# Stage one of a four-layer kernel: two issuers for the shift rows, and the expert weights loaded behind the last keys

**Trace summary.** One profiled execution on the slowest core, in us unless ns is written; L12 is line 12 of the kernel. 1 busy time (PEld: TensorE's weight loads), 2 busy tenths in 40 slices (PEclk: granted clock), 3 DMA queues, 4 the chain that ended last, 5 costly groups with the idle time before them and its releaser, 6 DMA issues. The chain is left out here.

```text
span 448.3 us, 8797 instructions; the slowest of 8 cores (440.4 to 448.3 us)
## 1 busy us (share of the span) xinstructions
PE 410.0 (91%) x3260; PEld 290.9 (65%) x3260; DVE 310.1 (69%) x712; ACT 262.2 (58%) x488; POOL 134.8 (30%) x192
## 2 busy tenths in 40 slices
PE   8999999999799999976999997999979998879995
PEld 8446455454445554335788886799757987658984
DVE  5467678998779997005655765677988565998544
ACT  3555677777567787953535532455557752489532
POOL 4549836427031100005200001100756201973010
PEclk9999999999879999985899998699969999999999
DMA  4322655234330300006860000000000000000000
GB/s 106 103 47 65 95 75 127 53 98 95 62 74 7 71 2 2 2 1 170 221 177 1 1 1 1 1 0 2 2 0 1 0 2 2 0 1 0 3 1 23
DMA packets 19163, 19.01 MB, mean 42 GB/s; under 512 B 11159, under 2 KB 16328, under 8 KB 19122
## 3 DMA queue, kind: packets, MB, share of 16 engines
q1 hardware_dynamic: 15410, 12.06, 10.4%
q0 software_dynamic: 3712, 6.41, 8.0%
HBM read 11.84 MB, written 0.79 MB: 28 GB/s over the span
## 5 line engine op out<-in xcount | busy, mean ns | idle before, releaser
L912 DVE TENSOR_REDUCE a1m_maxima<-a1m_side 128x1 f32<-128x512 f32 (+1 forms) x208 | 126.4, 665 | 23.2 <-PE a1m_side L680 22.6
L854 ACT ACTIVATE a1m_probs<-a1m_score 128x1024 f32<-128x1024 f32 (+1 forms) x104 | 106.3, 1025 | 32.5 <-PE a1m_score L743 31.9
L680 PE MATMUL a1m_side<-a_k,a_q 64*128 64x512 f32 (+1 forms) x256 | 76.0, 413 | 2.7 <-DMA a_k<-a_k_lo 2.6
L743 PE MATMUL a1m_score<-a_q,a_k 64*128 64x256 f32 (+1 forms) x416 | 74.3, 313 | 0.9 <-DMA a_q<-a1m_shift_rows 0.6
L680 PEld LDWEIGHTS a1m_side<-a_k,a_q 64*128 64x128 f32 x256 | 39.4, 187 | 45.0 <-issue 21.1
L774 PE MATMUL a1m_o<-a1m_probs,a_v 128*9 128x256 f32 (+1 forms) x832 | 65.6, 387 | 2.8 <-ACT a1m_oT L861 1.5
L743 PEld LDWEIGHTS a1m_score<-a_q,a_k 64*128 64x128 f32 (+1 forms) x416 | 47.3, 185 | 8.9 <-issue 7.1
L2033 ACT ACTIVATE arena<-e_score,e_bias_s,e_inverse_s 128x128 f32<-128x128 f32 (+1 forms) x64 | 30.1, 491 | 6.8 <-DVE e_bias_s L2175 6.7
L341 POOL DMA_DIRECT2D a_k<-a_k_hi x28 | 14.4, 520 | 60.6 <-ACT a1m_shift_rows L829 55.2
L1748 POOL TENSOR_TENSOR e_inverse_s<-e_norms_s,t_minus_half 128x8 f32<-128x8 f32 x16 | 26.6, 1669 | 14.6 <-DVE e_norms_s L2151 14.1
L1743 POOL TENSOR_TENSOR e_rstd_s<-e_var_s,t_minus_half 128x2 f32<-128x2 f32 x8 | 5.6, 700 | 80.0 <-DVE e_var_s L2065 79.8
(11 more groups left out here) (318 smaller groups left out, 874.9 us busy)
## 6 DMA issues: line engine op xcount, KB each, us to landing
arena<-in_L_ffn_W_dram POOLq DMA_DIRECT2D x16, 128.0 KB, 4.5
m_wqkv<-in_L_ffn_wqkv_dram SPq DMA_DIRECT2D x2, 768.0 KB
a_k<-a_k_hi SPq DMA_DIRECT2D x28, 50.0 KB
a_k<-a_k_hi POOLq DMA_DIRECT2D x28, 50.0 KB, 2.5
a_k<-a_k_lo POOLq DMA_DIRECT2D x28, 50.0 KB, 3.5
a_k<-a_k_lo SPq DMA_DIRECT2D x28, 50.0 KB
m_w<-in_L_ffn_W_dram SPq DMA_DIRECT2D x1, 1364.0 KB, 9.1
a_ctx<-in_ctx_dram SPq DMA_DIRECT2D x2, 576.0 KB
```

Of the source, the lines that this page charges most:

```text
L680: mm = pe.matmul(side[bank][:, j * width:(j + 1) * width], q4[b][rows, h0 // 2 + p, qt * P:(qt + 1) * P], k4[n % SLOTS][rows, p, at:at + w ...
L743: return pe.matmul(score_ps[step % 2][0:n, cols], k4[g % SLOTS][rows, p, t * P:t * P + n], q4[b][rows, h0 // 2 + p, :], start=True, stop=True)
L854: act.activation(probs[step % NPB][0:n, :], score_ps[step % 2][0:n, :], ACT.Exp, scale=float(HD1) ** -0.5).then_inc(probs_done, 1)
L912: dve.tensor_reduce(to, from_, X, ALU.max).then_inc(max_done, 1)
```

**Starting point.**

| | us |
|---|---|
| time before, median of 3 (lowest, highest) | 449.49 (448.98, 451.54) |
| the profiled execution | 450.16 |
| its span on core 5, the slowest | 448.3 |
| spans of the eight cores | 440.4 to 448.3 |
| busy: PE, VectorE, ScalarE, GpSimd | 410.0, 310.1, 262.2, 134.8 |
| mean granted clock of the cores | 0.954 (core 5) to 0.981 (core 0) |

**Reference program.**

```python
q = (x @ wq + bq).reshape(B, Sq, 16, 8).transpose(0, 2, 1, 3)
k = (y @ wk + bk).reshape(B, -1, 16, 8).transpose(0, 2, 1, 3)
v = (y @ wv + bv).reshape(B, -1, 16, 8).transpose(0, 2, 1, 3)
attn = softmax(q @ k.T / sqrt(8))
x = x + tanh(g_xattn[0]) * ((attn @ v) @ wo + bo)
# second layer: gated experts, weights W1, W2 (8 x 341 x 128 each) and W3
h1 = einsum('bsd,ehd->bseh', x, W1); h2 = einsum('bsd,ehd->bseh', x, W2)
```

**Patch.** SP keeps the transfer of the upper half's shift rows (index 0) and ScalarE issues that of the lower half (index 1), right after its own copy into the rows. The four parts of the expert weights, issued before after the placings of groups two to five, are issued after those of groups six and seven (parts zero and one) and, behind these, one each once the shift rows of groups six and seven have landed (parts two and three).

```diff
+        def place_shift(eng, g, i):
+
+            (b, h0), at = heads_of(g), HALF * i + SHIFT_ROW
+            eng.dma_start(q4[b][at:at + 2, h0 // 2:h0 // 2 + QP, :].bitcast(F32),
+                          shift_rows[g % 2][QH * i:QH * i + QH, :].bitcast(F32)).then_inc(shift_in[g % 2], 16)
+
         @block.sync
             for g in range(NGRP):
-                b, h0 = heads_of(g)
                 sp.wait_ge(shift_done, g + 1)
-                for i in range(2):
-                    at = HALF * i + SHIFT_ROW
-                    sp.dma_start(q4[b][at:at + 2, h0 // 2:h0 // 2 + QP, :].bitcast(F32),
-                                 shift_rows[g % 2][QH * i:QH * i + QH, :].bitcast(F32)).then_inc(shift_in[g % 2], 16)
+                place_shift(sp, g, 0)
         @block.gpsimd
+            def load(g):
+                pool.wait_ge(shift_in[g % 2], SHIFT_ROWS_IN * (g // 2 + 1))
+                k.load_experts(pool, g - 4)
+
             for g in range(NGRP - 2):
...
-                if g < 4:
-                    pool.wait_ge(shift_in[g % 2], SHIFT_ROWS_IN * (g // 2 + 1))
-                    k.load_experts(pool, g)
+                if g >= 4:
+                    load(g)
+            for g in range(NGRP - 2, NGRP):
+                load(g)
         @block.scalar
                     act.copy(shift_rows[n % 2][:], banks[bank][0:2 * QH, 0:S]).then_inc(shift_done, 1)
+                    act.wait_ge(shift_done, n + 1)
+                    place_shift(act, n, 1)
```

**Estimate beforehand.** The prediction took PE and VectorE together to set stage one's pace, apart from a key wait at 111 to 131 us. Terms 1.7 and 0.9 gone, 1 and 0.8 back, summed to 0.8 us less: 448.6 us, range 445.6 to 451.3.

**After the run.** Run time went down by 0.69%.

The changed kernel takes 445.87 us (445.41 to 446.64) against 449.26 for the kernel before on the same chip; the ratio is 0.9931, 95% interval 0.9913 to 0.995, so it is about 3.1 us faster. (The medians lie 3.4 us apart; each ratio here is taken over the fast runs alone, since some executions fall into a slower state.) The forecast was 448.6 in a range of 445.6 to 451.3.

What follows compares the result with a forecast made beforehand.

Steps and rivals of the forecast that it cites:

- 0.8 us less, and near 448.6: Whole kernel: sum of the stage-one gains and costs forecast; faster by over 0.5% given 0.31, within 0.5% 0.55, slower 0.14.
- The stall at 121 goes: Stage one, PE's wait at 121.17 us for group five's keys, idle 2.76 us, vanishes; 1.7 us gone.
- on the other cores 0.4 to 2.0 us: Stage one: size given for the same wait for group five's keys on the cores other than the profiled one.
- 1 us back: Group seven: keys with the 340 KB form behind them land near 161, first read at 159.3; stall of about 1 us.
- 0.9 gone: Stage one: split shift transfer lands about 0.65 us sooner, removing PE's three waits of 0.3 us each.
- 0.8 back: Stage one: ScalarE pays about 0.65 us eight times before the next exponential; 0.1 us each let through PE's slack.
- The strongest way to the other side: Stage one: PE waits 0.4 us in each of eight groups, group seven stalls 2.8 us with clock drop; time 452.0.
- The late parts cost nothing: After the placings: expert parts loaded late add no time, as the experts are first used at 203.7 us.

**Why the change gained three times what was forecast.**

The forecast was "0.8 us less, and near 448.6", from 449.49. The kernel was 3.1 us faster (ratio 0.9931). The direction was right and the time, 445.87, lies in the stated range, but 0.3 us above its lower end, and the outcome, faster by over 0.5%, had been given a chance of only 0.31. The mechanisms were in the main the right ones; the sizes of two terms were not.

**The main cause** is the removal of two kinds of DMA wait of TensorE in stage one. The larger one: one 340 KB expert load, issued behind the keys of group five, kept them from landing in time. Before, seven of eight cores waited 1.5 to 2.8 us for them (and three of the eight 0.4 to 1.0 us for the keys of group three, which have such a load behind them too). With only the two loads of that form taken away from behind the keys, no core waited for keys, the mean time from one group's shift copy (ScalarE's copy of the shift rows) to the next, in the stretch that holds the wait for group five, fell from 19.48 to 18.07 us, and the kernel was 2.3 us faster (ratio 0.9948). The smaller one: three waits of about 0.65 us for shift rows, which vanish as soon as the second of the two transfers is issued by ScalarE beside SP's. The two halves of the change overlap. The split alone gave about 2.2 us and the moved weights alone about 1.3, two figures whose intervals overlap too; with the split alone the stretch of group five's keys was already down to 17.97. That this comes of SP issuing its key transfers 1.1 us sooner is argued, not shown: one core that did so still waited 2.08 us.

**"The stall at 121 goes."** Right. Put at 1.7 us; taking the two 340 KB loads away made this stretch 1.41 us shorter on the mean of the cores, and the whole stage 1.69. The cause, the load behind the keys, is shown by that run. Its reading "on the other cores 0.4 to 2.0 us" mixed in a wait for group three's keys: of the other cores, one did not wait for group five's at all.

**"1 us back" at group seven.** This term was mis-sized. The same 340 KB load does run behind group seven's keys, and the wait is there, but only 0.43 to 1.21 us on five of eight cores; the stretch that holds it is 0.13 us longer on the mean than with all expert loads taken away from it (18.30 against 18.17). The estimate set the keys' landing equal to that of the load. That coincidence held at 121 (stall end 121.17, load landed 121.4) and does not hold as a rule: with the split alone, one core's stall ended at 118.61 and its load landed at 119.98. The keys need not wait for all of the load. The split matters here too: with the weights moved alone, and SP issuing both shift transfers, the wait was up to 1.79 us.

**"0.9 gone" for the shift rows.** Mis-sized by almost half. It took PE's idle time ahead of the matmul, 0.3 us. The weight load had been idle 0.6 to 0.8 us for the same transfer, and that is nearer to what the groups show. Take the time from one group's shift copy to the next: in the changed kernel with all weights late, against the kernel before with only the two 340 KB loads late (both free of key waits), the three stretches that had a shift wait are shorter by 0.51, 0.56 and 0.59, together 1.66 us, with ScalarE's cost already inside.

**"0.8 back" from ScalarE's issue.** Near in size, and by luck: it let 0.1 us each through in eight groups. The issue takes 0.62 to 0.66 us from group one on (1.22 or 1.49 the first time, by core), and the cost is uneven: in the same pair, the four stretches that had no shift wait are longer by 0.37, 0.15, 0.28 and 0.07, together 0.87 us, and what the other three pay is not separable. Net, the split is worth 0.77 us in the stage where no key is late, where the forecast had 0.1.

**The sum on the mean of the cores** comes out: 1.69 us from the 340 KB loads and 0.77 from the split, less 0.13 at group seven, make the 2.33 us by which the stage became shorter (129.58 to 127.25). The forecast had 1.7, 0.1 and 1.0 for the three.

**The slowest core** was left out of that sum, though the metric takes the worst of eight. In the execution that was profiled, core 5 waited 2.8 us, and its granted clock (the figure behind ScalarE's and GpSimd's busy times) fell behind the stall:

```profile
118.00:121.00 3.00, 0.92 (x14) 0.32 (x12) 1.34 (x6) 1.06 (x2) 0.00 (x0) 0.99 0.16 42
121.00:124.00 3.00, 2.83 (x18) 1.32 (x20) 1.29 (x2) 1.26 (x2) 0.00 (x0) 0.50 0.03 5
124.00:127.00 3.00, 3.00 (x20) 1.80 (x20) 1.51 (x3) 1.02 (x1) 2.98 (x6) 0.50 0.33 36
```

It lost 4.7 us against the changed kernel's usual core (131.82 against 127.11), twice the mean loss. With the weights moved alone the same happened at group seven: 1.79 us of stall, then 157 to 160 at 0.50, and that core was the slowest at 447.3. Not every long stall does this: before, core 4 stalled 2.04 us and stood at 0.50 from 121 to 124, while core 1 stalled 2.05 us and stayed at 1.00. How much the slowest core adds over many runs is less than this one shows: over 28 timed runs of the kernel before the longest span lay 3.1 us above the mean of the eight cores, over 11 of the changed one 2.7, which makes 0.4 us. That this closes the gap between 2.3 and 3.1 is therefore not shown. After the change the stage no longer picks the slowest core: all eight lie within 127.10 and 127.93 there, while their spans run from 438.2 to 444.1, and the slowest, core 3, is one of five at a granted clock of 0.90 from 250 to 300 (1.00 on cores 0 and 1), behind the stage. The Trainium skill, TensorE: Matmul & The Clock Gate, Part 1, gives half and full rate as the two states of the clock gate; the windows from 121 to 127 on core 5 at 0.50 and those of the undisturbed groups at 1.00 agree.

**The strongest way to the other side** (every exponential late by the whole issue, a full stall at group seven, 452.0) did not come. The value products waited 5.7 us in all for exponentials, 3.0 more than on the slowest core before, but the stretches without a shift wait grew by only the 0.87 us above. That VectorE's pace, for which the weight load waited 19.2 us against 19.1, hid the rest is argued from these waits.

**"The late parts cost nothing."** Right as the kernel has them: GpSimd's last load is issued at 178.1 to 179.7 and lands at 185.3 to 189.1, by core. The room has a limit. With all four parts issued from 176 us the groups ran as fast, and the kernel lost 4.1 us at the stage's closing barrier. There the last load landed at 196.3 to 198.3, and on each of the eight cores all engines restarted 5.0 to 5.1 us after it; in the other kernels they restarted 1.5 us after VectorE's last instruction. So the load has to land some 3.5 us before that instruction (an estimate, 5.0 less 1.5), and in the changed kernel it lands at least 9.1 us before. What fills the 5.0 us stays open.

**What to carry to other kernels.**

A bulk load issued right behind small, urgent transfers can hold them back although they were issued first; find the load by moving only that form, as here the wait went with one of the five behind the keys. On several cores, read a stall on every core and look at the granted clock behind it. Where an in-order engine waits for a transfer, read the idle time of the weight load as well as that of the matmul, and when loads are put off, leave them time to land well before the stage's last instruction (here about 3.5 us), even when nothing reads them yet.

**What the runs showed of the hardware.**

The 340 KB load took twice as long to land as one of 128 KB. Issues of GpSimd between 138 and 150 us of the changed kernel, core 3, with KB each and median us to landing:

```profile
arena<-in_L_ffn_W_dram POOLq DMA_DIRECT2D x4, 128.0 KB, 4.7
arena<-in_L_ffn_W_dram POOLq DMA_DIRECT2D x1, 340.0 KB, 9.5
```

By the bytes this is no surprise; that PE waited for no keys with four loads of 128 KB behind them, and that the fifth load, of 340 KB, cost 1.41 us, was one. The difference in form is 85 partitions against 128, in rows of 512 bytes in both; whether the form or only the added bytes did it was not tried. The Trainium skill, DMA: Bandwidth & Descriptors, section Issuing engines are not separate DMA queues, says that the transfers of SP, ScalarE and GpSimd run on the same sixteen engines and interleave, and its section Queues, rings and completion order that each engine takes turns between its queues. That the keys, half of them issued by SP, came too late behind a load from GpSimd agrees with it; which engines the 340 KB load used no run here shows.

Issuing one small transfer held SP for 0.64 us and ScalarE for 0.62, and ScalarE's first one in the stage for 1.22 or 1.49, so the time to issue has to be counted on the engine that issues. With one issue taken from SP, it was done with the keys' transfers 1.1 us sooner behind its start on the shift rows, on the mean of the cores (8.6 against 9.8 us).

A block's closing barrier followed GpSimd's last load: all engines went on 5.0 to 5.1 us after it had landed, on eight cores of eight, though the first wait for its data stands behind the barrier, in the next stage.
